# Layer 0 of a two-layer gated cross-attention kernel: the top-12 mask after exp on VectorE in the even steps, ahead of exp on GpSimd in the odd ones

## The chip, the core and the metric

The kernel runs on one core of one Trainium2 chip. The metric is the device time of the whole launch in microseconds (us), lower is better. TensorE is called PE in the profile, VectorE is DVE, ScalarE is ACT, GpSimd is POOL, and SyncE, which only issues DMAs, is SP. Each engine works through its own queue of instructions in order; engines wait for each other on semaphores alone.

## The reference, cut to what matters

Two transformer layers run over eight sequences of 512 tokens, with a context of 120 keys. Only the attention of layer 0 is touched:

```python
rel = einsum('bhqd,bhkd->bhqk', q, k) * scale          # 16 heads, 512 queries, 120 keys
top_rel = top_k(rel, 12)[0]
threshold = top_rel[..., -1:]                          # the 12th largest of the 120
attn = softmax(where(rel < threshold, -inf, rel))
out = einsum('bhqk,bhkd->bhqd', attn, v)
```

After it come the output projection, a gated residual, a layer norm, and a GELU feed-forward of 2048 hidden features. Layer 1 (a different attention and a ternary feed-forward) follows.

## The kernel before

**Turns and stations.** `layer0` works in nine turns. Turn b runs the attention of sequence b together with the feed-forward of sequence c = b - 1; the first turn (called turn 0 here) has attention alone, the last one feed-forward alone, and the seven between, turns 1 to 7, have both. A turn is a list of 43 stations k. Every engine has its own function that walks over the stations in the same order and issues what falls to it, so the order of work on an engine is fixed by hand. With r = k - 15, the attention runs in 16 steps i = 0 to 15, four heads by 128 queries each. Matrix products are made of three fp16 products (high by high, high by low, low by high).

**One step i, before.** PE makes the scores in bank `bS` at station r = i - 2 (line 551). ACT copies them to `sc[i % 5]` (line 403). DVE, one station ahead of the softmax, at r = i - 1, finds the threshold: MAX8 (line 759), MATCH_REPLACE8 (line 763), MAX8 (line 766), four of each, one per head; the third result `top2` holds the 12th largest. At r = i POOL runs `cut(i)`: it first waits for the threshold (`top_done`) and for PE's transposes of step i - 2 (`pt_ps`, since `ex` has two buffers), then issues four TENSOR_SCALAR (line 321: a huge negative number where the score is under the threshold) and one TENSOR_TENSOR over all four heads (line 325: add the scores). At r = i + 1 ACT scales the row maximum (line 409) and runs four exps on `ex` that also add up the row (line 415; each comes with an ACTIVATION_READ_ACCUMULATOR). At r = i + 2 PE transposes the four heads into bank `bP` (line 561; it waits for `e_done(i)`, and for `pt_copy(i - 1)` as there is one `bP`); ACT then copies them to `pt` (line 424), and at r = i + 3 PE multiplies by the values (line 571).

**What else lies in these stations.** Once in four stations DVE normalises the output of 128 queries (lines 741, 746), splits it (771), adds the residual (777) and takes statistics. From the feed-forward, PE has a quarter of a down projection, 12 products of 128x512, after the attention work at stations r = 1, 2, 3, 4, 6, 7, 8, 10, 11, 12, 14, 15 and 18 (`DOWN_AT`), none at 5, 9 and 13, though 9 and 13 have the output projection; DVE has `hidden_low` (line 791, a TENSOR_TENSOR) and `w2_low` (line 811, a SCALAR_TENSOR_TENSOR), both with two inputs in SBUF, at r up to 4. At station r = 1 DVE's order is `hidden_low(15)`, the threshold of step 2, `w2_low`. SP's queue (loads) and the DMAs on ACT's are not touched.

Of the kernel before, what the change touches and what calls it, by code (L numbers as in the profile page):

```python
# [7 lines left out]
ALU = mybir.AluOpType  # L8
ACT = mybir.ActivationFunctionType
# [19 lines left out]
HG = 4  # L29
NG = H // HG  # L30
# [30 lines left out]
ZROWS = 96  # L61
ROPE_T = 12
BLOCKED = float(2.0 ** 100)


class Signal:
# [28 lines left out]
def wait(eng, s, b, n):  # L95

    eng.wait_ge(s.sem, s.at(b, n))


def layer0(nc, io):  # L100
# [6 lines left out]
    with ExitStack() as ctx:  # L107
# [105 lines left out]
        dv = sig("dv", DVE_LINKS)  # L213

        rstd_done = sig("rstd_done", 2 * NT)
        pen_done, cut_done = sig("pen_done", STEPS), sig("cut_done", STEPS)
        x_out = sig("x_out", 16)

        block = ctx.enter_context(nc.Block())
# [65 lines left out]
        @block.gpsimd  # L285
        def _(pool):
            prime(pool, [rstd_done, pen_done, cut_done])
            for dst, src in ((gates[:, 0:2], io["g_xattn"]), (gates[:, 2:4], io["g_ffn"]),):
                pool.dma_start(dst, src.partition_broadcast(P)).then_inc(s_const, 16)
            pool.dma_start(hp[0][0:1, :], io["L0_xattn_bo"].partition_broadcast(1)).then_inc(s_const, 16)  # L290
            pool.dma_start(hp[0][64:65, :], io["L0_xattn_bv"].partition_broadcast(1)).then_inc(s_const, 16)
            pool.dma_start(bq[:], io["L0_xattn_bq"]).then_inc(s_const, 16)
            pool.dma_start(bk[:], io["L0_xattn_bk"]).then_inc(s_const, 16)
            nc.gpsimd.memset(ident[:], 0.0).then_inc(s_id0, 1)
            nc.gpsimd.memset(kb[0][:], 0.0).then_inc(s_id0, 1)
            nc.gpsimd.memset(kb[1][:], 0.0).then_inc(s_id0, 1)
            nc.gpsimd.memset(half[:], -0.5).then_inc(s_id0, 1)
            nc.gpsimd.memset(upper[:], 0.0).then_inc(s_id0, 1)
            nc.gpsimd.memset(lower[:], 0.0).then_inc(s_id0, 1)
            nc.gpsimd.memset(bow[:], 0.0).then_inc(s_id0, 1)  # L300
            nc.gpsimd.memset(b2w[:], 0.0).then_inc(s_id0, 1)
            pool.wait_ge(s_id0, 8)
            nc.gpsimd.memset(upper[0:64, :], 1.0).then_inc(s_id0, 1)
            pool.wait_ge(s_id0, 9)
            nc.gpsimd.memset(lower[64:P, :], 1.0).then_inc(s_id0, 1)
            pool.wait_ge(s_id0, 10)
            nc.gpsimd.affine_select(out=ident[:], in_=ident[:], compare_op=ALU.not_equal, fill=1.0, base=0,
                                    pattern=[[-1, P]], channel_multiplier=1).then_inc(s_setup, 1)

            def turn(b, c, nxt):  # L310
                def power(n):
                    wait(pool, var_done, b, n + 1)
                    nc.gpsimd.tensor_tensor(rstd[:, n:n + 1], vare[:, n:n + 1], half[:], ALU.pow).then_inc(rstd_done.sem, 1)  # L313

                def cut(i):
                    wait(pool, top_done, b, i + 1)
                    if i >= 2:
                        wait(pool, pt_ps, b, i - 1)
                    pool.nop(nofuse=True)
                    for j in range(HG):  # L320
                        ins = nc.gpsimd.tensor_scalar(ex[i % 2][:, j, :], sc[i % NSC][:, j, :],  # L321
                                                      top2[i % NSC][:, j, TOP - 9:TOP - 8], LOWEST, ALU.is_lt, ALU.mult)
                    ins.then_inc(pen_done.sem, 1)
                    wait(pool, pen_done, b, i + 1)
                    nc.gpsimd.tensor_tensor(ex[i % 2][:], ex[i % 2][:], sc[i % NSC][:], ALU.add).then_inc(cut_done.sem, 1)  # L325

                if b is not None:
                    for k in range(STATIONS):
                        r = k - REAR
                        if k < NT:  # L330
                            power(k)
                        if 0 <= r < STEPS:
                            cut(r)
                        if (r - RES_AT) % 4 == 0 and 0 <= (r - RES_AT) // 4 < NT:
                            power(NT + (r - RES_AT) // 4)

            turns(pool, turn)

        @block.scalar
        def _(act):  # L340
# [11 lines left out]
            def turn(b, c, nxt):  # L352
# [40 lines left out]
                def attention(k):  # L393
# [5 lines left out]
                    if 0 <= s < STEPS:  # L399
                        wait(act, s_ps, b, s + 1)  # L400
                        if s >= NSC:
                            wait(act, cut_done, b, s - NSC + 1)
                        nc.scalar.activation(sc[s % NSC][:], four(bS[:, 0:HG * KEYS]), ACT.Copy).then_inc(s_copy.sem, 1)  # L403
                    if 1 <= r <= STEPS:
                        i = r - 1
                        wait(act, max_done, b, i + 1)
                        if i >= 2:
                            wait(act, e_done, b, i - 1)
                        nc.scalar.activation(nb[:, i % 2, :].unsqueeze(2), top1[i % NSC][:, :, 0:1], ACT.Copy, scale=-EXP0)\
                            .then_inc(nb_done.sem, 1)  # L410
                        wait(act, nb_done, b, i + 1)
                        wait(act, cut_done, b, i + 1)
                        for j in range(HG):
                            h = i % NG * HG + j
                            ins = nc.scalar.activation(ex[i % 2][:, j, :], ex[i % 2][:, j, :], ACT.Exp,  # L415
                                                       bias=nb[:, i % 2, j:j + 1], scale=EXP0,
                                                       accum_out=rsum[:, i // NG, h:h + 1])
                        ins.then_inc(e_done.sem, 1)
                    if 2 <= r < STEPS + 2:
                        i = r - 2  # L420
# [55 lines left out]
        def _(pe):  # L476
# [13 lines left out]
            def turn(b, c, nxt):  # L490
# [47 lines left out]
                def attention(k_):  # L538
# [13 lines left out]
                                lambda h: kb[h][:, g].rearrange("p h n -> p (h n)"), 0, 1).then_inc(s_ps.sem, 1)  # L552
                    if 2 <= r < STEPS + 2:
                        i = r - 2
                        wait(pe, e_done, b, i + 1)
                        if i:
                            wait(pe, pt_copy, b, i)
                        else:
# [81 lines left out]
        def _(dve):  # L640
            vec = nc.vector
            chain = Chain(dv.sem)
            prime(dve, [cx_lo, k_full, k_lo, v_done, q_lo, x_lo, var_done, xn_done, top_done, o_norm, ao_lo,
                        res1, res2, w1_lo, w2_lo, h_lo, max_done, b2_lo, dv])
            dve.wait_ge(s_const, 96)
            vec.tensor_scalar(bq[:], bq[:], WS, None, ALU.mult).then_inc(s_bias, 1)
            vec.tensor_scalar(bk[:], bk[:], WS, None, ALU.mult).then_inc(s_bias, 1)
# [16 lines left out]
            def turn(b, c, nxt):  # L664
# [59 lines left out]
                def attention(k):  # L724
# [13 lines left out]
                    if r % 4 == 3 and 0 <= (r - 7) // 4 < NT:  # L738
                        t = (r - 7) // 4
                        wait(dve, e_done, b, NG * (t + 1))  # L740
                        i = chain.add(vec.reciprocal(rinv[:, t, :], rsum[:, t, :]))
                        after(i)
                        wait(dve, o_ps, b, NG * (t + 1))
# [6 lines left out]
                    if 0 <= s < STEPS:  # L750
# [2 lines left out]
                            wait(dve, k_lo, b, 1)  # L753
                        hold(s_copy, s + 1)
                        if s >= NSC:
                            hold(cut_done, s - NSC + 1)
                            hold(nb_done, s - NSC + 1)
                        for j in range(HG):
                            ins = vec.max(top1[s % NSC][:, j, :], sc[s % NSC][:, j, :])
# [5 lines left out]
                        for j in range(HG):  # L765
                            ins = vec.max(top2[s % NSC][:, j, :], rep[:, j, :])  # L766
                        ins.then_inc(top_done.sem, 1)
                    if (r - AO_T) % 4 == 0 and 0 <= (r - AO_T) // 4 < NT:
                        t = (r - AO_T) // 4
                        wait(dve, ao_hi, b, t + 1)  # L770
# [1112 lines left out]
```

## Time and profile before

| | |
|---|---|
| median of 3 runs | 3014.2 us (3013.12 to 3018.76) |
| the profiled execution | 3012.48 us; its span 3010.7 us |
| mean granted TensorE clock | 0.947 of full speed (1.00 is 2.4 GHz, 0.50 is 1.2 GHz) |
| a turn with both halves | 160.5 us (turn 2: first cut 390.42, that of turn 3: 550.96) |
| POOL, one cut | 4 x 0.687 us and 1.20 us, 128 cuts |

The profile's busy time of PE counts pipelined products by their latency, so what tells whether PE stands is the idle time in brackets in its timeline. A timeline row is: start, duration, engine, line, operation, output tile <- input tiles, shape, count; in brackets the idle time ahead of it and who ended it. Rows with a count are runs of equal instructions. A row's duration includes pipeline latency; the distance from start to start is what an instruction takes from its engine.

### The profile page before, as it was taken

How to read it: one execution, taken by the hardware profiler on the slowest of the kernel's cores; microseconds unless marked ns; L12 is line 12 of the kernel's file. 1: busy time of each engine (PE TensorE's matmuls, PEld its weight loads, DVE VectorE, ACT ScalarE, POOL GpSimd, SP SyncE). 2: the span in 40 equal slices, each digit the busy share in tenths (PEclk: the TensorE clock that was granted, in tenths of full speed). 3: DMA queues.
4: the chain of work that ended last, by engine and by line, in shares of the span. 5: the costliest groups of instructions: out<-in, count | busy, mean ns of one | idle time of the engine just before them, and what ended most of it. 6: DMA issues, size and time to landing. Idle time of an engine off the chain costs nothing. (4 is left out here: it accounts for less than half of the span.)

```text
span 3010.7 us, 45293 instructions
## 1 busy us (share of the span) xinstructions
PE 2602.1 (86%) x15456; PEld 1476.2 (49%) x15456; DVE 1780.0 (59%) x4630; ACT 1523.5 (51%) x4179; POOL 769.1 (26%) x980
## 2 busy tenths in 40 slices
PE   3789999999999999992388989989899898998988
PEld 1545455554545464541255464544645446454453
DVE  3668585867676766752365464654646556465552
ACT  2556474746474656552654363533535345353452
POOL 1808071625445361700010100201002020020200
PEclk8699999999999999996599999999999999999999
DMA  2030313122131404044200000000000000000000
GB/s 84 1 123 22 113 45 101 58 87 71 64 95 35 124 15 127 14 133 155 72 1 18 15 1 18 15 18 15 1 18 15 18 15 9 10 15 18 15 1 14
DMA packets 66964, 134.85 MB, mean 45 GB/s; under 512 B 8137, under 2 KB 9161, under 8 KB 64688
## 3 DMA queue, kind: packets, MB, share of 16 engines
q1 hardware_dynamic: 62032, 123.23, 12.9%
q10 hardware_dynamic: 4224, 8.39, 0.8%
q8 instruction: 125, 2.05, 0.3%
q14 instruction: 103, 0.84, 0.1%
q0 software_dynamic: 480, 0.34, 0.1%
HBM read 106.77 MB, written 16.78 MB: 41 GB/s over the span
## 5 line engine op out<-in xcount | busy, mean ns | idle before, releaser
L321 POOL TENSOR_SCALAR ex<-sc,top 128x120 f32<-128x120 f32 x512 | 358.5, 716 | 354.4 <-DVE top L766 324.5
L415 ACT ACTIVATE ex<-ex,nb 128x120 f32<-128x120 f32 x512 | 195.6, 383 | 78.1 <-POOL ex L325 76.2
L1210 POOL TENSOR_TENSOR l_rstd<-l_vare,l_half 128x1 f32<-128x1 f32 x64 | 40.8, 638 | 623.9 <-DVE l_vare L1647 623.9
L482 PE MATMUL bM<-w2xh,hxh 128*128 128x512 f16 x512 | 197.8, 386 | 0.0
L1350 ACT ACTIVATE l_ex<-l_sc,l_nb 128x120 f32<-128x120 f32 x512 | 195.7, 383 | 4.1
L483 PE MATMUL bM<-w2xl,hxh 128*128 128x512 f16 x512 | 197.4, 386 | 0.0
L484 PE MATMUL bM<-w2xh,hxl 128*128 128x512 f16 x512 | 196.6, 384 | 0.0
L325 POOL TENSOR_TENSOR ex<-ex,sc 128x480 f32<-128x480 f32 x128 | 157.9, 1234 | 10.7
L1318 ACT ACTIVATE l_qkth<-l_bT 128x512 f16<-128x512 f32 x128 | 76.4, 597 | 144.9 <-PE l_bT L1529 144.9
L561 PE MATMUL bP<-ident,ex 128*120 128x128 f32 x512 | 86.4, 296 | 57.9 <-ACT pt L424 29.3
L403 ACT ACTIVATE sc<-bS 128x480 f32<-128x480 f32 x128 | 72.7, 568 | 124.3 <-PE bS L484 124.0
L763 DVE MATCH_REPLACE8 rep<-top,sc 128x120 f32<-128x120 f32 x512 | 131.2, 268 | 0.0
L313 POOL TENSOR_TENSOR rstd<-vare,half 128x1 f32<-128x1 f32 x64 | 41.3, 646 | 350.6 <-DVE vare L681 350.6
L791 DVE TENSOR_TENSOR hxl<-hp,hxh 128x512 f16<-128x512 f32 x128 | 93.9, 734 | 56.1 <-ACT hxh L379 56.1
L1299 ACT ACTIVATE l_rl<-l_bW,l_fsc 128x512 f32<-128x512 f32 x64 | 44.0, 687 | 159.4 <-PE l_bW L1461 159.4
L1380 PE MATMUL l_bW<-l_owh,l_aoth 128*128 128x512 f16 x256 | 97.7, 382 | 31.1 <-DVE l_xr L1819 31.1
L1802 DVE TENSOR_TENSOR l_sc<-l_bS,l_pen 128x480 f32<-128x480 f32 x128 | 83.5, 652 | 64.4 <-PE l_bS L1382 64.4
L1727 DVE CAST l_hx1h<-l_rl 128x512 f16<-128x512 f32 x64 | 27.3, 427 | 159.3 <-ACT l_rl L1301 159.3
L1299 ACT ACTIVATE l_rl<-l_bS,l_fsc 128x512 f32<-128x512 f32 x64 | 44.0, 687 | 146.1 <-PE l_bS L1461 146.1
L1744 DVE TENSOR_TENSOR l_qktl<-l_bT,l_qkth 128x512 f16<-128x512 f32 x128 | 88.1, 688 | 47.8 <-ACT l_qkth L1318 46.0
L1727 DVE CAST l_hx0h<-l_rl 128x512 f16<-128x512 f32 x64 | 34.1, 534 | 138.9 <-ACT l_rl L1301 138.9
L766 DVE MAX8 top<-rep 128x8 f32<-128x120 f32 x512 | 107.8, 273 | 14.0 <-DVE rep L763 0.9
(432 smaller groups left out, 7919.4 us busy)
## 6 DMA issues: line engine op xcount, KB each, us to landing
w1r<-w SPq DMA_DIRECT2D x128, 256.0 KB, 2.7
w2r<-w SPq DMA_DIRECT2D x128, 256.0 KB, 2.7
xin<-x SPq DMA_DIRECT2D x8, 1024.0 KB, 5.7
xb<-xr SPq DMA_DIRECT2D x8, 1024.0 KB, 4.8
mid<-xb ACTq DMA_DIRECT2D x8, 1024.0 KB, 4.4
l_xin<-mid SPq DMA_DIRECT2D x8, 1024.0 KB, 5.6
out<-l_xo SPq DMA_DIRECT2D x8, 1024.0 KB, 4.3
l_xo<-L_ffn_w_fc SPq DMA_DIRECT2D x2, 1024.0 KB, 6.7
```

Of the source, the lines that this page charges most:

```text
L321: ins = nc.gpsimd.tensor_scalar(ex[i % 2][:, j, :], sc[i % NSC][:, j, :], top2[i % NSC][:, j, TOP - 9:TOP - 8], LOWEST, ALU.is_lt, ALU.mult)
L325: nc.gpsimd.tensor_tensor(ex[i % 2][:], ex[i % 2][:], sc[i % NSC][:], ALU.add).then_inc(cut_done.sem, 1)
L415: ins = nc.scalar.activation(ex[i % 2][:, j, :], ex[i % 2][:, j, :], ACT.Exp, bias=nb[:, i % 2, j:j + 1], scale=EXP0, accum_out=rsum[:, i ...
L482: mm(out, lhs(0), rhs(0), start=(k == 0), stop=False)
L483: mm(out, lhs(0), rhs(1), start=False, stop=False)
L484: return mm(out, lhs(1), rhs(0), start=False, stop=(k == n - 1))
L763: ins = vec.match_replace(rep[:, j, :], top1[s % NSC][:, j, :], sc[s % NSC][:, j, :], LOWEST)
L766: ins = vec.max(top2[s % NSC][:, j, :], rep[:, j, :])
L791: vec.tensor_tensor(hx[1][:, m, :], hp[m % 2][:], hx[0][:, m, :], ALU.subtract).then_inc(h_lo.sem, 1)
L1350: ins = nc.scalar.activation(ex[i % 2][:, j, :], sc[i % 3][:, j, :], ACT.Exp, bias=nb[:, i % 2, j:j + 1], scale=EXP1, accum_out=rsum[:, i ...
L1380: mm(out, lhs(0), rhs(0), start=(k == 0), stop=False)
L1744: vec.tensor_tensor(qkt[1][:, hs, :], four(bT[0][:]), qkt[0][:, hs, :], ALU.subtract).then_inc(qt_lo.sem, 1)
```

## The change

Steps with odd i stay as they are. In the eight even steps POOL does nothing. ACT's exps read `sc` itself, write `ex`, and give no row sums; before them ACT now waits for PE's transposes of step i - 2, as POOL did. DVE then masks: four SCALAR_TENSOR_TENSOR, `ex = (sc >= threshold) * ex`, each with the row sum as accumulator output. These stand in DVE's queue at station r = i + 1, behind the threshold search of step i + 2, and wait for `e_done(i)`. PE's transposes of an even step wait for the new signal `mask_done` in place of `e_done`. The reuse of `sc` is released by `mask_done` for even steps. No DMA is added, removed or moved.

```diff
+def on_pool(i):
+    return i % 2 == 1
+def cuts(n):
+    return sum(on_pool(i) for i in range(n))
+def masks(n):
+    return n - cuts(n)
...
-        pen_done, cut_done = sig("pen_done", STEPS), sig("cut_done", STEPS)
+        pen_done, cut_done = sig("pen_done", cuts(STEPS)), sig("cut_done", cuts(STEPS))
+        mask_done = sig("mask_done", masks(STEPS))
...
-                        if 0 <= r < STEPS:
+                        if 0 <= r < STEPS and on_pool(r):
                             cut(r)
...
                         if s >= NSC:
-                            wait(act, cut_done, b, s - NSC + 1)
+                            if on_pool(s - NSC):
+                                wait(act, cut_done, b, cuts(s - NSC + 1))
+                            else:
+                                wait(act, mask_done, b, masks(s - NSC + 1))
...
+                        if on_pool(i):
+                            wait(act, cut_done, b, cuts(i + 1))
...
+                        else:
+                            if i >= 2:
+                                wait(act, pt_ps, b, i - 1)
+                            for j in range(HG):
+                                ins = nc.scalar.activation(ex[i % 2][:, j, :], sc[i % NSC][:, j, :], ACT.Exp,
+                                                           bias=nb[:, i % 2, j:j + 1], scale=EXP0)
                         ins.then_inc(e_done.sem, 1)
...
-                        wait(pe, e_done, b, i + 1)
+                        if on_pool(i):
+                            wait(pe, e_done, b, i + 1)
+                        else:
+                            wait(pe, mask_done, b, masks(i + 1))
...
+                        if masks(NG * (t + 1)):
+                            wait(dve, mask_done, b, masks(NG * (t + 1)))
                         i = chain.add(vec.reciprocal(rinv[:, t, :], rsum[:, t, :]))
...
                         ins.then_inc(top_done.sem, 1)
+                    i = r - 1
+                    if 0 <= i < STEPS and not on_pool(i):
+                        wait(dve, e_done, b, i + 1)
+                        wait(dve, top_done, b, i + 1)
+                        for j in range(HG):
+                            h = i % NG * HG + j
+                            ins = vec.scalar_tensor_tensor(ex[i % 2][:, j, :], sc[i % NSC][:, j, :],
+                                                           top2[i % NSC][:, j, TOP - 9:TOP - 8], ex[i % 2][:, j, :],
+                                                           ALU.is_ge, ALU.mult, accum_out=rsum[:, i // NG, h:h + 1])
+                        ins.then_inc(mask_done.sem, 1)
```

## Rows read from the trace of the kernel before

**Rows 1.** The page, part 1: busy us, share of span, instructions.
```profile
PE 2602.1 (86%) x15456; PEld 1476.2 (49%) x15456; DVE 1780.0 (59%) x4630; ACT 1523.5 (51%) x4179; POOL 769.1 (26%) x980
```

**Rows 2.** Timeline of PE in turn 2.
```profile
398.24 1.11 PE L561 MATMUL bP<-ident,ex 128*120 128x128 f32 x4 [3.46 <-ACT ex L415]
...
408.04 0.60 PE L561 MATMUL bP<-ident,ex 128*120 128x128 f32 x4
...
412.49 0.60 PE L561 MATMUL bP<-ident,ex 128*120 128x128 f32 x4
...
415.63 0.62 PE L561 MATMUL bP<-ident,ex 128*120 128x128 f32 x4 [1.12 <-ACT pt L424]
...
448.39 0.60 PE L561 MATMUL bP<-ident,ex 128*120 128x128 f32 x4
...
452.45 0.60 PE L561 MATMUL bP<-ident,ex 128*120 128x128 f32 x4
...
456.76 0.60 PE L561 MATMUL bP<-ident,ex 128*120 128x128 f32 x4
...
464.08 0.62 PE L561 MATMUL bP<-ident,ex 128*120 128x128 f32 x4 [1.59 <-ACT pt L424]
...
493.35 0.38 PE L482 MATMUL bM<-xtbh,w1x0h 128*128 128x512 f16 x1 [2.16 <-DVE xb L796]
```

**Rows 3.** Timeline of DVE in turn 2.
```profile
390.17 0.67 DVE L791 TENSOR_TENSOR hxl<-hp,hxh 128x512 f16<-128x512 f32 x1
390.76 0.68 DVE L811 SCALAR_TENSOR_TENSOR w2xl<-w2r,w2xh 128x512 f16<-128x512 f32 x1
391.36 0.83 DVE L759 MAX8 top<-sc 128x8 f32<-128x120 f32 x4
...
394.26 1.48 DVE L791 TENSOR_TENSOR hxl<-hp,hxh 128x512 f16<-128x512 f32 x1
395.66 0.83 DVE L759 MAX8 top<-sc 128x8 f32<-128x120 f32 x4
...
411.70 1.62 DVE L811 SCALAR_TENSOR_TENSOR w2xl<-w2r,w2xh 128x512 f16<-128x512 f32 x1
413.24 0.83 DVE L759 MAX8 top<-sc 128x8 f32<-128x120 f32 x4
```

**Rows 4.** Timeline of POOL in turn 2.
```profile
390.42 3.49 POOL L321 TENSOR_SCALAR ex<-sc,top 128x120 f32<-128x120 f32 x4 [42.82 <-DVE top L766]
...
394.00 1.19 POOL L325 TENSOR_TENSOR ex<-ex,sc 128x480 f32<-128x480 f32 x1
395.17 3.12 POOL L321 TENSOR_SCALAR ex<-sc,top 128x120 f32<-128x120 f32 x4
...
408.80 2.68 POOL L321 TENSOR_SCALAR ex<-sc,top 128x120 f32<-128x120 f32 x4 [0.47 <-PE bP L561]
411.57 1.20 POOL L325 TENSOR_TENSOR ex<-ex,sc 128x480 f32<-128x480 f32 x1
413.25 2.68 POOL L321 TENSOR_SCALAR ex<-sc,top 128x120 f32<-128x120 f32 x4 [0.48 <-PE bP L561]
...
457.68 2.77 POOL L321 TENSOR_SCALAR ex<-sc,top 128x120 f32<-128x120 f32 x4
```

**Rows 5.** Timeline of ACT in turn 2: the scores' copy and the exps of one step.
```profile
412.69 0.57 ACT L403 ACTIVATE sc<-bS 128x480 f32<-128x480 f32 x1 [1.13 <-PE bS L484]
...
413.39 0.39 ACT L415 ACTIVATE ex<-ex,nb 128x120 f32<-128x120 f32 x1
413.69 0.19 ACT L415 ACTIVATION_READ_ACCUMULATOR ex<-ex,nb 128x1 f32 x1
413.78 0.38 ACT L415 ACTIVATE ex<-ex,nb 128x120 f32<-128x120 f32 x1
```

**Rows 6.** Busy time by stretch: us, PE, PEld, DVE, ACT, POOL; granted clock; DMA.
```profile
398.20:401.70 3.50, 3.46 (x11) 1.76 (x12) 3.30 (x14) 3.09 (x13) 3.42 (x5) 0.51 0.10 28
415.60:418.00 2.40, 2.37 (x18) 1.80 (x19) 2.30 (x16) 1.14 (x6) 2.32 (x4) 1.00 0.00 0
464.00:468.00 4.00, 3.92 (x25) 2.54 (x26) 0.69 (x1) 1.01 (x2) 0.00 (x0) 1.00 0.02 4
493.80:497.20 3.40, 3.40 (x10) 1.20 (x9) 2.23 (x5) 2.28 (x3) 0.93 (x1) 0.50 0.88 310
...
430.00:445.00 15.00, 15.00 (x97) 9.68 (x96) 14.07 (x68) 9.49 (x38) 13.19 (x18) 1.00 0.00 1
```

**Rows 7.** Timeline of POOL in turn 0, two cuts in a row.
```profile
87.33 2.68 POOL L321 TENSOR_SCALAR ex<-sc,top 128x120 f32<-128x120 f32 x4
...
91.27 2.68 POOL L321 TENSOR_SCALAR ex<-sc,top 128x120 f32<-128x120 f32 x4
```

More of the change, by code:

```diff
@@ L323, in cut @@
                     ins.then_inc(pen_done.sem, 1)
-                    wait(pool, pen_done, b, i + 1)
+                    wait(pool, pen_done, b, cuts(i + 1))
                     nc.gpsimd.tensor_tensor(ex[i % 2][:], ex[i % 2][:], sc[i % NSC][:], ALU.add).then_inc(cut_done.sem, 1)
@@ L411, in attention @@
                         wait(act, nb_done, b, i + 1)
[L412 to L417, printed above, removed]
+                        if on_pool(i):
+                            wait(act, cut_done, b, cuts(i + 1))
+                            for j in range(HG):
+                                h = i % NG * HG + j
+                                ins = nc.scalar.activation(ex[i % 2][:, j, :], ex[i % 2][:, j, :], ACT.Exp,
+                                                           bias=nb[:, i % 2, j:j + 1], scale=EXP0,
+                                                           accum_out=rsum[:, i // NG, h:h + 1])
+                        else:
[4 more added lines that the diff above has]
+                                                           bias=nb[:, i % 2, j:j + 1], scale=EXP0)
                         ins.then_inc(e_done.sem, 1)
@@ L755, in attention @@
                         if s >= NSC:
-                            hold(cut_done, s - NSC + 1)
+                            if on_pool(s - NSC):
+                                hold(cut_done, cuts(s - NSC + 1))
+                            else:
+                                hold(mask_done, masks(s - NSC + 1))
                             hold(nb_done, s - NSC + 1)
@@ L767, in attention @@
                         ins.then_inc(top_done.sem, 1)
+                    i = r - 1
+                    if 0 <= i < STEPS and not on_pool(i):
+                        wait(dve, e_done, b, i + 1)
+                        wait(dve, top_done, b, i + 1)
+                        for j in range(HG):
+                            h = i % NG * HG + j
+                            ins = vec.scalar_tensor_tensor(ex[i % 2][:, j, :], sc[i % NSC][:, j, :],
+                                                           top2[i % NSC][:, j, TOP - 9:TOP - 8], ex[i % 2][:, j, :],
+                                                           ALU.is_ge, ALU.mult, accum_out=rsum[:, i // NG, h:h + 1])
+                        ins.then_inc(mask_done.sem, 1)
                     if (r - AO_T) % 4 == 0 and 0 <= (r - AO_T) // 4 < NT:
```

2 lines of the change are left out of this document (1 added, 1 removed).

## The prediction, made before the changed kernel ran

> **What bounds the kernel now.** I read the page first, then the timelines of PE, DVE, POOL and ACT through one turn, since a share of busy time says nothing of a stage. On the page PE is busy 86% of the span and POOL 26% [rows 1]. POOL being the slowest engine per instruction in this attention, the reader might expect it to set the pace. The timeline of PE says otherwise: in turns 1 to 7 PE is idle in few places. Step 0's transposes wait 3.46 us, those of step 4 1.12, those of step 15 1.59 [rows 2]; from 415.63 to 464.08 no row of PE has an idle time. The transposes of steps 2 and 3 start 4.45 us apart (408.04, 412.49 [rows 2]) with PE back to back. So PE is the bound of turns 1 to 7: what the change saves on POOL and ACT is worth only what it takes out of those three gaps, and whatever makes an even step's transposes late is paid in full, seven times. In turn 0 there is no feed-forward, and there POOL sets the pace: 3.94 us a step (87.33 to 91.27 [rows 7]).
>
> Two more things must be seen. A DVE instruction with two SBUF inputs and a POOL instruction don't run side by side here. Line 811 takes 0.60 us from start to start when POOL rests (390.76 to 391.36 [rows 3]), but 1.54 when it meets a TENSOR_TENSOR (411.70 to 413.24 [rows 3], POOL 411.57 to 412.77 [rows 4]): it ran after POOL had ended. The other way, the cut at 390.42 took 3.49 instead of 2.68, because lines 791 and 811 were running [rows 3, 4]. MAX8, with one input, isn't touched. And a pause of PE can cost more than itself: after the gap of 3.46 the granted clock is 0.51 for 3.5 us, the lower of its two levels (1.2 GHz), and four transposes take 1.11 us instead of 0.60; after the gap of 2.16 at 493.35 it is 0.50 for 3.4 us; after the gaps of 1.12 and 1.59 it is 1.00 [rows 2, 6].
>
> **What is removed.** 64 of 128 cuts: 256 TENSOR_SCALAR of some 0.67 us and 64 TENSOR_TENSOR of 1.20, 250 us of POOL; and 256 accumulator reads on ACT, some 0.1 us each from start to start (413.39, read 413.69, next exp 413.78 [rows 5]). Neither bounds turns 1 to 7, so I cost both at nothing there.
>
> **What is added.** 64 masks of four SCALAR_TENSOR_TENSOR with accumulator output. The trace has none with this shape or this output on DVE. Nearest rows: four MAX8 on the same 128x120 take 0.83 us together, 0.19 from start to start [rows 3]; the accumulator read of ACT shows 0.19 and costs about 0.1 from start to start [rows 5]. Lower end 0.19 each, upper 0.19 + 0.19; I take 0.33, so 1.3 us for an undisturbed mask and 0.17 for its end and the semaphore. The Trainium skill, "Vector Engine (DVE) Microarchitecture Reference", section "Points that are easy to get wrong", says that this form runs at half rate with two SBUF sources other than bf16. Line 811 has two such sources, fp32 and fp16, and passes 512 elements in 0.60 us, less per element than MAX8 with its 120 in 0.19 [rows 3], so the row speaks against it; by the rule a mask would be some 0.5 us longer and the sum about 20 us higher.
>
> **The new wait, and what queues behind it.** DVE now stands at `e_done(i)` with the next threshold searches behind it, and PE's transposes behind the mask. The exps of step i start 0.90 after the transposes of step i - 1 (412.49; copy 412.69, exps 413.39 [rows 2, 5]), so `e_done` comes at about +2.2. At +0.76 (412.49 to 413.25, 408.04 to 408.80 [rows 2, 4]) POOL starts the odd cut i + 1, since it too waited for those transposes. Its four TENSOR_SCALAR take to about +3.45, its TENSOR_TENSOR +3.5 to +4.7. The mask thus always meets the cut. Three outcomes: DVE keeps its turn through four instructions (as lines 791 and 811 did together against a waiting POOL [rows 3, 4]), the transposes start at +4.2; they alternate one by one (the accumulator reads between them leave a pause that 791 to 811 lacked), +5.6; one POOL instruction gets in between, +4.8. I take the middle one, as no row decides, and keep the ends.
>
> Then, per turn of the seven, against PE's spacing before:
>
> - Step 0. DVE ends `hidden_low` at 394.86, as POOL's first cut no longer slows it (it was 395.66, after the row of 1.48 us that met the TENSOR_TENSOR of 394.00 [rows 3, 4]), and the search of step 2 takes 2.90 (391.36 to 394.26 [rows 3]), to 397.76. The cut of step 1, which starts once `hidden_low` lets it, has its TENSOR_TENSOR from about 397.5 to 398.7, and the mask runs after it: 398.6 + 1.3 + 0.17 = 400.05 instead of 398.24. So +1.8; +0.5 if mask and POOL didn't meet. The direct exp is early, but it is not last any more: the search of step 2 is.
> - Steps 2, 6 and 8, taken alike: 4.8 - 4.45 = +0.35 each (0 to 1.15).
> - Step 4, which has no down projection ahead of it: before 3.14 (412.49 to 415.63), now 4.8, so +1.65. PE's gap there becomes 2.8 us, longer than the 2.16 after which the granted clock was 0.50, so +1.7 more (3.5 us at half the clock [rows 2, 6]). Ends +0.55 and +4.1.
> - Step 10: DVE is busy 14.07 of the 15 us from 430 [rows 6]; the mask of step 8 pushes the search of step 12, so that the mask of step 10 arrives within the TENSOR_TENSOR of cut 11: +1.5 (0.2 to 1.5).
> - Step 12: before 4.06 (448.39 to 452.45 [rows 2]), now 4.8: +0.75 (0 to 1.5).
> - Steps 14 and 15: the cut of step 15 still can't start before PE's transposes of step 13 (456.76, cut 457.68 [rows 2, 4]), so the 1.59 gap stays; a mask in its way costs +0.4 (-0.3 to +0.8).
>
> Sum 1.8 + 1.05 + 3.35 + 1.5 + 0.75 + 0.4 = 8.85 us a turn, 62 for seven. Turn 0: POOL's 7.88 a pair of steps falls away, but the odd loop (transposes 1.2 at the low clock and the way to POOL, cut 4.0, a mask met 0.8, exps 1.6, copy 0.6) needs about 8.3: +3 (-8 if DVE alone set the pace, +5). Together +65 on the profiled execution's 3012.5 us, 3077.5; that execution lies 1.7 under the median of the runs, so 3079 as a time.
>
> **The rivals.**
>
> - *DVE keeps the port.* Step 0 costs 1.8, step 4 1.05 and no low clock, step 10 1.5, step 15 0.8, the others nothing: 5.15 a turn, 36 and 2 in turn 0: 3052. For it: POOL waited through two DVE instructions [rows 3, 4]. Against: those had no accumulator read between them.
> - *One by one.* 1.8 + 3.45 + 4.15 + 1.5 + 1.5 + 0.45 = 12.85 a turn, 90 + 5: 3109. For it: the cut at 395.17 was 0.44 long because a DVE instruction that had waited went first [rows 3, 4], so who waits is served next. The Trainium skill, "SBUF — State Buffer", section "Who interferes with whom", says the pair of ports is given to whichever instruction starts first, for that whole instruction; by that rule masks and cuts take turns. The rows agree for one instruction against one.
> - *They hardly meet* (the 120-element instructions hold the port too briefly to matter): step 0 +1.0, step 4 +0.55, the rest near nothing, 1.45 a turn, turn 0 nothing: 3024.
> - *Faster: POOL was the pace after all.* Where the cuts of odd steps are ready early, step 15's gap closes, 7 x 1.6 = 11, and turn 0 goes at DVE's pace, 8; with step 0 at +0.5 seven times that is -15.5: 2999. It decides if cut 15 is over by 460, which asks that it starts before 456; against it the wait for the transposes of step 13 at 456.76 [rows 2], which stays.
>
> **How the numbers follow.** Chances: one instruction in between 0.34, one by one 0.28, port kept 0.20, hardly meet 0.10, faster 0.08. The likeliest gives 3079. The range leaves out the faster case and what lies beyond alternation: 3022 to 3114. A measurement of this kernel can tell about 0.2%, 6 us, from no change; 3024 lies little beyond it, so a good half of that case goes to no change: slower 0.86, same 0.06, faster 0.08.
>
> **What would show it.** In the changed profile: PE's gap ahead of step 0's transposes near 5.3 us instead of 3.46, released by DVE; step 4's gap 2 to 4 us; new idle rows ahead of steps 2, 10 and 12; step 15's gap still 1.2 to 2.4. DVE's new SCALAR_TENSOR_TENSOR at 0.2 to 0.3 us when POOL rests and 0.6 to 1.4 when it doesn't, with four in a row telling which of the three outcomes holds. POOL's busy time falls by some 250 us and nothing comes of it. I would be wrong if PE's spacing of the even steps stays at 4.45, which would mean that masks fit between +2.2 and PE's need, or if the transposes of step 0 come no later than 398.2 in turn 2.

## The result and the profile after

The changed kernel takes 3069.1 us (median; 3065.45 to 3071.06) where the kernel before took 3013.7 in the same session: ratio 1.0179, 95% interval 1.0162 to 1.0197, 1.8% slower. The profiled execution took 3070.73 us, its span is 3068.9. The forecast was 3079, with 3022 to 3114 as its range.

The page, part 1 (busy us, share of the span, instructions), answers to [rows 1]:

```profile
PE 2641.7 (86%) x15456; PEld 1490.6 (49%) x15456; DVE 1848.7 (60%) x5142; ACT 1503.0 (49%) x3923; POOL 511.7 (17%) x660
```

GpSimd gave up 257 us and ScalarE 20; VectorE took on 69. PE's share stayed at 86% while the span grew by 58. What stalls is told by the timeline of PE in turn 2, against [rows 2] (start, duration, what, idle time ahead and who ended it; the transposes are now line 588, the mask line 806):

```profile
412.35 1.11 PE L588 MATMUL bP<-ident,ex 128*120 128x128 f32 x4 [4.98 <-DVE ex L806]
418.40 0.60 PE L588 MATMUL bP<-ident,ex 128*120 128x128 f32 x4
...
431.19 1.11 PE L588 MATMUL bP<-ident,ex 128*120 128x128 f32 x4 [1.87 <-DVE ex L806]
438.83 0.60 PE L588 MATMUL bP<-ident,ex 128*120 128x128 f32 x4
...
463.21 0.65 PE L588 MATMUL bP<-ident,ex 128*120 128x128 f32 x4 [0.85 <-DVE ex L806]
...
483.71 0.62 PE L588 MATMUL bP<-ident,ex 128*120 128x128 f32 x4 [1.43 <-ACT pt L448]
```

Three gaps end with the mask: step 0 (4.98, was 3.46), step 4 (1.87, was 1.12), step 10 (0.85, was none). The gap of step 15 is still there and still ends with the copy on ScalarE. Over the span the waits of PE's sequencer add up to this (waiter, what it waited for: us in total, times, longest):

```profile
PE bP L588 <- DVE ex L806: 65.6, 25, 5.0
PE bP L588 <- ACT pt L448: 14.6, 10, 3.0
```

Behind such gaps the clock tells the rest. Busy time by stretch in turn 2 (us, PE, PEld, DVE, ACT, POOL; then the granted clock), behind step 0, behind step 4, behind step 15, and at the start of the next feed-forward:

```profile
412.30:417.30 5.00, 4.95 (x14) 2.36 (x15) 4.69 (x23) 1.88 (x7) 0.00 (x0) 0.51 0.21 52
...
431.10:434.40 3.30, 3.21 (x14) 2.75 (x15) 3.06 (x20) 2.10 (x9) 1.09 (x1) 0.50 0.00 0
434.40:438.20 3.80, 3.80 (x11) 1.40 (x10) 3.20 (x17) 0.00 (x0) 0.00 (x0) 0.57 0.01 2
...
485.20:489.70 4.50, 4.50 (x16) 1.92 (x14) 0.02 (x1) 0.00 (x0) 0.00 (x0) 0.62 0.01 4
...
516.00:520.00 4.00, 4.00 (x20) 1.82 (x19) 3.11 (x7) 2.79 (x5) 0.93 (x1) 1.00 0.95 301
```

Before, a turn had the lower level (1.2 GHz) in two places, behind step 0 and behind the gap of 2.16 at the feed-forward's start [rows 6]. Now turn 2 has it in three, behind steps 0, 4 and 15, and no longer at the feed-forward. Turns 4, 5 and 7 are like it, turn 1 has it behind steps 0 and 4 and at the feed-forward. Turns 3 and 6 also have three, steps 0, 15 and the feed-forward, and there step 4 is spared although its gap is the same 1.87.

How masks and cuts meet is seen in VectorE's timeline of the masks of steps 0 and 14, to be read with the cuts below:

```profile
410.33 1.16 DVE L806 SCALAR_TENSOR_TENSOR ex<-sc,top,ex 128x120 f32<-128x120 f32 x1
411.42 0.08 DVE L806 DVE_READ_ACCUMULATOR ex<-sc,top,ex 128x1 f32 x1
411.42 0.33 DVE L806 SCALAR_TENSOR_TENSOR ex<-sc,top,ex 128x120 f32<-128x120 f32 x1
411.69 0.08 DVE L806 DVE_READ_ACCUMULATOR ex<-sc,top,ex 128x1 f32 x1
...
477.37 0.44 DVE L806 SCALAR_TENSOR_TENSOR ex<-sc,top,ex 128x120 f32<-128x120 f32 x1
...
477.74 0.33 DVE L806 SCALAR_TENSOR_TENSOR ex<-sc,top,ex 128x120 f32<-128x120 f32 x1
...
478.00 0.47 DVE L806 SCALAR_TENSOR_TENSOR ex<-sc,top,ex 128x120 f32<-128x120 f32 x1
```

The cuts of steps 1 and 15 on GpSimd, which answer to [rows 4]:

```profile
407.10 2.97 POOL L335 TENSOR_SCALAR ex<-sc,top 128x120 f32<-128x120 f32 x4 [46.91 <-DVE top L798]
410.15 1.20 POOL L339 TENSOR_TENSOR ex<-ex,sc 128x480 f32<-128x480 f32 x1
...
477.31 2.77 POOL L335 TENSOR_SCALAR ex<-sc,top 128x120 f32<-128x120 f32 x4
```

Undisturbed, a mask instruction takes 0.265 us from start to start (411.42 to 411.69), its accumulator read included. The first one of step 0 meets GpSimd's TENSOR_TENSOR and ends when that does. Those of step 14 run beside four TENSOR_SCALAR; two of the three shown are 0.11 and 0.14 us longer than 0.33, and the four TENSOR_SCALAR take 2.77 us together in place of 2.68: nobody waits a whole instruction.

The spacing of the transposes of a turn is the measure for all that follows. T(i) is the start of the four transposes of step i on PE; "turns 1 to 7" is the time from T(0) of turn 1 to T(15) of turn 7. Before, it is 1266.39 - 237.68 = 1028.7 us; after, 1319.89 - 244.06 = 1075.8. So 47.1 of the 58.2 us lie there; T(0) of turn 1 comes 6.4 later (of which 1.5 is its own step 0 and 4.9 turn 0), and 4.7 lie behind the last step, in parts that the change doesn't touch. The busy time of that stretch, before and after (us; PE, PEld, DVE, ACT, POOL; then the granted clock):

```profile
237.68:1266.39 1028.71, 967.25 (x5427) 543.75 (x5428) 736.00 (x2493) 614.51 (x1755) 477.58 (x602) 0.98 0.23 71
244.06:1319.89 1075.83, 994.92 (x5428) 554.25 (x5428) 791.66 (x2930) 594.47 (x1528) 253.80 (x325) 0.95 0.22 68
```

PE's idle time in it grows from 61.5 to 80.9 us, so longer gaps are 19.4 of the 47.1. In the rest PE is busy longer with the same instructions, as more of them run at the lower clock.

### The profile page after: what moved, and what is told of

Read it like the earlier page. It is cut to its first block and busy times, and to the rows that moved or that the text cites. A ratio compares the mean times of both kernels' runs of the same rounds, so it can differ in the third digit from the quotient of the medians.

```text
span 3068.9 us, 45254 instructions
## 1 busy us (share of the span) xinstructions
PE 2641.7 (86%) x15456; PEld 1490.6 (49%) x15456; DVE 1848.7 (60%) x5142; ACT 1503.0 (49%) x3923; POOL 511.7 (17%) x660
## 5 line engine op out<-in xcount | busy, mean ns | idle before, releaser
L335 POOL TENSOR_SCALAR ex<-sc,top 128x120 f32<-128x120 f32 x256 | 175.7, 703 | 607.4 <-DVE top L798 356.8
L506 PE MATMUL bM<-w2xh,hxh 128*128 128x512 f16 x512 | 205.0, 400 | 0.0
L507 PE MATMUL bM<-w2xl,hxh 128*128 128x512 f16 x512 | 204.2, 399 | 0.0
L508 PE MATMUL bM<-w2xh,hxl 128*128 128x512 f16 x512 | 202.9, 396 | 0.0
L433 ACT ACTIVATE ex<-ex,nb 128x120 f32<-128x120 f32 x256 | 97.8, 383 | 84.1 <-POOL ex L339 83.2
L588 PEld LDWEIGHTS bP<-ident,ex 128*120 128x120 f32 x512 | 67.0, 150 | 113.4 <-DVE ex L806 79.0
L806 DVE SCALAR_TENSOR_TENSOR ex<-sc,top,ex 128x120 f32<-128x120 f32 x256 | 94.6, 422 | 26.8 <-ACT ex L440 26.5
```

The source lines that it names most:

```text
L506: mm(out, lhs(0), rhs(0), start=(k == 0), stop=False)
L507: mm(out, lhs(0), rhs(1), start=False, stop=False)
L508: return mm(out, lhs(1), rhs(0), start=False, stop=(k == n - 1))
L588: ins = nc.tensor.transpose(bP[0:KEYS, j * P:(j + 1) * P], ex[i % 2][:, j, :], ident[:])
```

## The experiments

**Which masks cost.** Three runs took the edit apart, the third a control of the second: step 0 given back to GpSimd; the down projection of one station moved, so that PE has 2.6 us of products ahead of step 4; the same in the kernel before.

```diff
 def on_pool(i):
-    return i % 2 == 1
+    return i % 2 == 1 or i == 0
```

> Step 0 goes back to POOL, the other seven even steps stay masked on DVE. Theory (time is lost only where a mask ends after PE wants its transposes: steps 0, 4 and 10 of each turn): the gap ahead of step 0 returns to 3.46 us from 4.98, the stretch of low clock behind it from 5.0 to 3.5 us, so 2.2 us a turn seven times and some 2 us in turn 0: 3052. Rival (DVE's added load makes everything late, wherever it lies): one mask of eight less, 7 us: 3062.

Measured: 3058.68 us, ratio 1.0146 (1.0128 to 1.0165), turns 1 to 7 in 1064.7. Step 0's gap is 3.47 again. But only some 10 of the expected 17 us came back. In four turns step 2, now the first mask, took step 0's place: its transposes come 5.05 to 5.21 after those of step 1 in place of 4.45, with a gap of 0.44 to 0.60 that ends with the mask. In the other three the clock stays low behind step 0 as long as with the change, T(1) comes 6.42 to 6.61 behind T(0) where it was 5.26 in the mean before, and step 2 has no gap. What decides between the two was not settled. The cost of a step is not its own.

```diff
-DOWN_AT = [REAR + n for n in (1, 2, 3, 4, 6, 7, 8, 10, 11, 12, 14, 15, 18, 22, 24, 25)]
+DOWN_AT = [REAR + n for n in (1, 2, 3, 4, 5, 7, 8, 10, 11, 12, 14, 15, 18, 22, 24, 25)]
```

> The changed kernel with the quarter of a down projection of station r = 6 placed at r = 5, so that step 4 has PE work ahead of it and odd step 5 has the short station. Theory: step 4's gap of 1.87 us and the low clock behind it go (0.75 + 3.16 us a turn against the kernel before), step 5 gets a gap of about 1.1 with the clock at 1.00: 27 us less, 3042. Rival (the low clock there has another cause, or follows the short station): only the 0.75, 5 us, 3064, or nothing.

> The same placement in the kernel before, as a control. Theory: there the short station costs a gap of 1.1 us whichever step has it, so 3014 within 4 us. If the placement itself were a gain, this run shows how much of the gain of the changed kernel with it is not the change's.

Measured: with the change 3056.11 us, 1.0134 (1.0118 to 1.0149), turns 1 to 7 in 1062.0; in the kernel before 3016.86, 1.0006 (0.9995 to 1.0017), and 1028.7, as ever. With products ahead of it, step 4 has no gap and there is no low clock behind it in any turn, which shows that the bare station was what made it dear. Yet 13 us came back where 27 were expected (turns 1 to 7 are 13.9 shorter). The gap of 1.12 moved to step 5, as in the control, and step 6 now has a new one of 0.44: its mask (435.17) starts behind the search of step 8, and its last instruction meets GpSimd's TENSOR_TENSOR of 435.90 and takes 1.27 us.

**The collision with TENSOR_TENSOR.** GpSimd's TENSOR_TENSOR of an odd step waits for the mask of the step before:

```diff
                     wait(pool, pen_done, b, cuts(i + 1))
+                    wait(pool, mask_done, b, masks(i))
```

> POOL's TENSOR_TENSOR of odd step i waits until the mask of step i - 1 is done, so that no mask meets it; the four TENSOR_SCALAR may still run beside it. Theory (only the TENSOR_TENSOR holds a mask up, by 0.85 us in step 0 and 1.0 in step 10; TENSOR_SCALAR costs it 0.1 each): gap ahead of step 0 4.1 us, none ahead of step 10, 1.7 us a turn, 12 in all: 3057. Rival (masks and all POOL instructions take turns): step 10 keeps its gap, at most 3 us less: 3066.

Measured: 3050.04 us, 1.0113 (1.0098 to 1.0128), some 20 us less than the change (1.0179 - 1.0113 = 0.0066), where 12 were expected. PE's transposes of steps 0 and 4 in turn 2:

```profile
405.42 1.11 PE L589 MATMUL bP<-ident,ex 128*120 128x128 f32 x4 [4.15 <-DVE ex L807]
...
423.61 0.65 PE L589 MATMUL bP<-ident,ex 128*120 128x128 f32 x4 [2.24 <-DVE ex L807]
```

Step 0's gap falls to 4.15, so the collision was 0.83 of its 1.52, and step 10's vanishes. Step 4 keeps its gap, 2.24 or 2.25 in four turns and 1.87 to 2.13 in the other three: its mask meets no TENSOR_TENSOR, but it starts (422.42) 0.9 us behind the end of its exps, as the search of step 6 stands ahead of it, and ahead of that a `w2_low` that waits 0.90 us for ScalarE. So the collision is shown as one cause, and not the larger one.

**Where the mask stands in VectorE's queue.** I took the search of step i + 2 ahead of the mask for the main cause and moved the mask in front of it.

```diff
+                    i = r - 1
+                    if 0 <= i < STEPS and not on_pool(i):
+                        wait(dve, e_done, b, i + 1)
...
                     s = k - TOPK_AT
                     if 0 <= s < STEPS:
...
-                    i = r - 1
-                    if 0 <= i < STEPS and not on_pool(i):
-                        wait(dve, e_done, b, i + 1)
...
```

> The mask of every even step stands ahead of the threshold search of step i + 2 in DVE's queue instead of behind it. Theory (the place in the queue makes the masks late and brings them into POOL's TENSOR_TENSOR): the gap ahead of step 0 falls from 4.98 to about 1.6 us and the low clock behind it goes, 5 us a turn; step 4's gap falls to about 1.5, step 10's is gone or small: 6 to 9 us a turn, 3008 to 3027. Rival (DVE's load as such): no more than 10 us less than the changed kernel, 3059, since DVE does the same work.

> All even steps masked on DVE, each mask ahead of the search, and the quarter of the down projection at r = 5 in place of 6. Theory: against the mask-first kernel step 4's remaining gap of about 0.3 us more than before and any low clock behind it go: 5 to 20 us less than that one, about 3005. Rival: nothing, if with early masks step 4 was no loss any more.

Measured: 3070.69 us, 1.0184 (1.0169 to 1.0199), and with the moved down projection 3066.3, 1.0170 (1.0155 to 1.0185). The first missed its range by 44 us, the second its figure by 61, and the theory that the order in the queue is the main cause falls. PE's timeline of the first of the two in turn 2 shows why:

```profile
407.42 0.65 PE L588 MATMUL bP<-ident,ex 128*120 128x128 f32 x4 [1.57 <-DVE ex L784]
412.25 0.62 PE L588 MATMUL bP<-ident,ex 128*120 128x128 f32 x4 [0.98 <-ACT pt L448]
...
424.75 0.65 PE L588 MATMUL bP<-ident,ex 128*120 128x128 f32 x4 [1.55 <-DVE ex L784]
...
452.44 0.39 PE L506 MATMUL bM<-w2xh,hxh 128*128 128x512 f16 x1 [1.18 <-DVE xb L838]
...
458.51 0.39 PE L506 MATMUL bM<-w2xh,hxh 128*128 128x512 f16 x1 [0.97 <-DVE xb L838]
...
475.01 0.65 PE L588 MATMUL bP<-ident,ex 128*120 128x128 f32 x4 [0.93 <-DVE ex L784]
479.92 1.08 PE L588 MATMUL bP<-ident,ex 128*120 128x128 f32 x4 [2.97 <-ACT pt L448]
```

Step 0 did what was expected: its gap is 1.57 in place of 4.98. But where VectorE now stands still ahead of a mask until the exps are done (1.01 us ahead of that of step 8, to 442.70), all that is queued behind it is late, among it the feed-forward's residual (line 838), and PE, which needs its bank `bM` back, waits 1.18 and 0.97 us for that. Ahead of the mask of step 12 VectorE stands for 1.96 us; behind it come the searches of steps 14 and 15 and the statistics of a residual, for which GpSimd waits ahead of its last cut. That cut starts 3.4 us behind the transposes of step 13 in place of 0.9, and the gap of step 15 doubles from 1.43 to 2.97. One wait was exchanged for several others.

**Step 0 alone.** All other steps on GpSimd, the mask behind the search of step 2 in one run and ahead of it in the other:

```diff
 def on_pool(i):
-    return i % 2 == 1
+    return i > 0
```

> Of the change only step 0: its exp straight from the scores, its mask on DVE behind the search of step 2; all other steps as before on POOL. Theory: the gap ahead of step 0 is 4.98 us as with the whole change, 1.5 us and 0.7 of low clock a turn, so 3016 + 15 = 3031. Rival (step 0 is no loss by itself, the other masks are): 3016 or, as step 0's exp is early, less.

> The same with the mask of step 0 ahead of the search of step 2. Theory: step 0's transposes come 1.9 us earlier than in the kernel before, its gap is 1.6 us with no low clock behind it, 3.1 us a turn: 3016 - 22 = 2994. Rival (something behind step 0, the cut and exp of step 1, takes the gain back): 3010 to 3016.

Measured: behind the search 3041.13 us, 1.0089 (1.0074 to 1.0104), turns 1 to 7 in 1049.9; ahead of it 3028.51, 1.0045 (1.0028 to 1.0062), and 1043.6. So one mask of eight, in the place where the change puts it, makes half of the loss. As giving step 0 back returned only some 10 us, the prices of single masks don't add up. 3031 was expected, and 10 us more came: step 0's gap is 4.99, as expected, but in three turns of six the clock is also low behind step 15, whose gap of 1.61 is as before, and the stretch from T(15) to the next T(0) takes 97.0 to 98.4 us there and 96.2 in the others. Ahead of the search the mask was to gain 20 us and lost 13. Measured from the start of step 0's search, T(0) does come at 9.1 us in place of 11.0, but T(4) at 27.4 in place of 28.4, with a gap of 2.26 there and the lower clock behind it in six turns of seven:

```profile
403.91 0.65 PE L588 MATMUL bP<-ident,ex 128*120 128x128 f32 x4 [1.57 <-DVE ex L784]
...
422.27 1.08 PE L588 MATMUL bP<-ident,ex 128*120 128x128 f32 x4 [2.26 <-ACT pt L448]
```

The lines of that run around the first cuts, VectorE first:

```profile
406.67 0.67 DVE L853 SCALAR_TENSOR_TENSOR w2xl<-w2r,w2xh 128x512 f16<-128x512 f32 x1
...
410.16 1.56 DVE L853 SCALAR_TENSOR_TENSOR w2xl<-w2r,w2xh 128x512 f16<-128x512 f32 x1
...
414.54 1.57 DVE L853 SCALAR_TENSOR_TENSOR w2xl<-w2r,w2xh 128x512 f16<-128x512 f32 x1
```

and GpSimd's of the cuts of steps 2 to 4:

```profile
406.95 2.94 POOL L335 TENSOR_SCALAR ex<-sc,top 128x120 f32<-128x120 f32 x4 [0.56 <-DVE top L808]
409.98 1.20 POOL L339 TENSOR_TENSOR ex<-ex,sc 128x480 f32<-128x480 f32 x1
411.15 3.12 POOL L335 TENSOR_SCALAR ex<-sc,top 128x120 f32<-128x120 f32 x4
414.36 1.20 POOL L339 TENSOR_TENSOR ex<-ex,sc 128x480 f32<-128x480 f32 x1
415.54 3.12 POOL L335 TENSOR_SCALAR ex<-sc,top 128x120 f32<-128x120 f32 x4
```

The cut of step 2 waits for its threshold, whose search stands behind the mask. From then on the two engines have fallen into step: `w2_low` (line 853) starts just after a TENSOR_TENSOR, waits for it, and then holds up the next TENSOR_SCALAR, so that a cut takes 4.39 us (411.15 to 415.54) in place of 3.95, just PE's own 4.45. GpSimd can't make up its delay before step 4.

The next two runs took `w2_low` out of those stations, by making the second feed-forward weights ready three stations earlier, alone and with the mask of step 0 ahead of the search:

```diff
-W2_LAG = 4
+W2_LAG = 1
...
-                        if m == NM + 4:
+                        if m == NM + W2_LAG:
```

> The kernel before with the conversion of the second feed-forward weights three stations earlier (W2_LAG 1 in place of 4), so that no 128x512 SCALAR_TENSOR_TENSOR (the line w2_low) stands between the threshold searches of steps 3 to 5. A control for the next run. Theory: in the kernel before, the cuts of steps 2 to 4 already wait for PE's transposes, so the attention steps keep their spacing (4.45, 4.45, 3.14 for steps 2, 3, 4): the time stays within 0.3% of before, unless the earlier loads of these weights hold up the feed-forward's first half, which would show as PE idle between the last transposes of a turn and the first of the next.

> Only step 0 masked on VectorE, its mask ahead of the search of step 2, and W2_LAG 1. Theory (VectorE's w2_low and GpSimd's TENSOR_TENSOR have fallen into step: each waits a whole instruction for the other, w2_low takes 1.56 us and each cut 4.39 in place of 3.97, so that GpSimd arrives late at step 4): without w2_low there the cuts take 3.9 to 4.0 us, step 4's gap goes back from 2.26 to about 1.1 us with no low clock behind it, and what is left is the 1.9 us saved ahead of step 0: 10 to 14 us less than the control with W2_LAG 1. Rival (the mask's 1.3 us ahead of the search of step 2 is what makes steps 2 to 4 late, whatever VectorE does afterwards): step 4's gap stays near 2.2 us and the time is 10 to 15 us above the control, as it was above the kernel before without this edit.

Measured: the control 3032.47 us, 1.0051 (1.0034 to 1.0068), with the mask 3031.22, 1.0044 (1.0029 to 1.0059). Neither theory holds whole. The collisions are gone, the cuts take 3.95:

```profile
412.58 2.95 POOL L335 TENSOR_SCALAR ex<-sc,top 128x120 f32<-128x120 f32 x4 [0.75 <-DVE top L808]
...
416.80 2.69 POOL L335 TENSOR_SCALAR ex<-sc,top 128x120 f32<-128x120 f32 x4
...
420.75 2.69 POOL L335 TENSOR_SCALAR ex<-sc,top 128x120 f32<-128x120 f32 x4
```

and step 4's gap in turn 2 is 1.41 where the control has 1.36, with the lower clock behind it in three turns in place of six. That part of the theory is shown. But the gain of step 0 isn't kept either: in turn 2, from the start of the first search, the mask brings T(0) 1.9 us forward (10.97 to 9.09), T(1) 0.7 (14.66 to 13.92), T(2) 0.2 (19.13 to 18.91) and T(4) 0.15 (26.96 to 26.81). Steps 1 and 2 wait for searches and cuts that begin no sooner, the cut of step 2 for the search behind the mask (0.75). PE's gap was only moved from step 0 to steps 1, 2 and 4. As the control itself is 0.5% slower than before (its stretch from T(15) to the next T(0) is 96.1 to 98.0 in place of 94.7), this is no version to keep.

**Which steps, or how many.** If places decide and not numbers, the odd steps can be masked as well, and step 15 alone should gain: there PE waits for a cut, while VectorE and ScalarE are idle and no search is queued.

```diff
 def on_pool(i):
-    return i % 2 == 1
+    return i % 2 == 0
```

> The other parity: GpSimd cuts the even steps, VectorE masks the odd ones, as many masks and as many cuts as in the change. Theory (what costs is which steps are masked, not how many: steps 0 and 4, which have nothing of PE's to hide them, are again cut as before, and step 15 gains): no loss at steps 0 and 4 and no low clock behind step 4, 1.5 us gained at step 15, up to 1 us lost at step 9 or 11 where VectorE is busy nearly all the time: between 12 us less and 5 us more than before. Rival (the number of masks is what costs, through VectorE's load and the ports that it shares with GpSimd): as the change, 40 to 60 us more.

```diff
 def on_pool(i):
-    return i % 2 == 1
+    return i != 15
```

> Only step 15 is masked on VectorE; all other steps are cut on GpSimd as before. In the trace of the kernel before, step 15 is where GpSimd sets the end: its cut can't start before the transposes of step 13, ScalarE is idle for 1.88 us ahead of its exps (to 461.83), VectorE for 3.87 (to 464.45), and PE waits 1.59 us ahead of the transposes (464.08). Theory (the mask pays where VectorE is idle, no search is queued behind it and the cut is what PE waits for): the exps start at about 459.95 and end at 461.2, the mask runs without a wait from 461.2 to 462.4, the transposes start at about 462.5: 1.5 us less a turn, seven or eight times, so 10 to 12 us less than before, 0.35 to 0.4%. Rival (the gap only moves: the output projection behind it, or the start of the feed-forward, is held by something else): the gap ahead of step 15 closes, the spacing to the next turn grows by as much, and the time is within 0.1% of before.

Measured, odd steps masked: 3031.92 us, 1.0023 (1.0014 to 1.0032), 2 us beyond the upper end expected, and far from the rival's 40 to 60. Turns 1 to 7 take 1028.8 us, as before to 0.1: the 56 masks of these turns cost nothing in sum, with losses and gains in it. PE in turn 2:

```profile
408.80 1.11 PE L588 MATMUL bP<-ident,ex 128*120 128x128 f32 x4 [3.47 <-ACT ex L433]
414.92 0.65 PE L588 MATMUL bP<-ident,ex 128*120 128x128 f32 x4 [0.77 <-DVE ex L806]
...
427.02 0.63 PE L588 MATMUL bP<-ident,ex 128*120 128x128 f32 x4 [1.13 <-ACT pt L448]
...
460.89 0.65 PE L588 MATMUL bP<-ident,ex 128*120 128x128 f32 x4 [0.72 <-DVE ex L806]
...
475.33 0.65 PE L588 MATMUL bP<-ident,ex 128*120 128x128 f32 x4 [0.30 <-DVE ex L806]
```

The gaps of steps 0 and 4 are as before, steps 1 and 11 have new ones of 0.77 and 0.72, step 15 gains 1.3. In the mean of the turns, T(1) comes 0.8 us later behind T(0) and T(11) 1.1 later behind T(9); T(15) comes 1.4 sooner behind T(14), and the next T(0) 0.8 sooner behind T(15), as the clock is low at the feed-forward's start in three turns of six and no longer in all. What is left is turn 0, where T(0) to T(15) grows from 62.3 to 68.8.

Only step 15 masked: 3004.44 us beside 3024.95 of the kernel before on the same chip, ratio 0.9939 (0.9925 to 0.9953), 0.6% faster than before. Turns 1 to 7 take 1010.5 us, 18 less. PE in turn 2:

```profile
458.34 0.60 PE L588 MATMUL bP<-ident,ex 128*120 128x128 f32 x4
460.24 0.65 PE L588 MATMUL bP<-ident,ex 128*120 128x128 f32 x4
...
489.64 0.38 PE L506 MATMUL bM<-xtbh,w1x0h 128*128 128x512 f16 x1 [2.16 <-DVE xb L838]
```

ScalarE's exps of step 15 and the first mask instruction on VectorE:

```profile
457.75 1.26 ACT L440 ACTIVATE ex<-sc,nb 128x120 f32<-128x120 f32 x4
```

```profile
459.04 0.34 DVE L806 SCALAR_TENSOR_TENSOR ex<-sc,top,ex 128x120 f32<-128x120 f32 x1 [0.69 <-ACT ex L440]
```

The exps need no cut and start 0.6 us ahead of T(14), where they started 1.2 behind it; VectorE is waiting when they end, and T(15) follows T(14) after 1.90 us in place of 3.48, in each of the seven turns: 11 us, as expected, and 1.2 more in turn 0. The rest I had not expected: the gap of 2.16 at the feed-forward's start is still there, but the clock behind it stays at the higher level in all six turns, and the stretch from T(15) to the next T(0) is 93.2 in five turns of six, where it was 94.7.

```profile
489.80:493.20 3.40, 3.40 (x17) 1.56 (x16) 2.23 (x5) 3.20 (x5) 0.74 (x1) 1.00 0.83 301
```

It answers to the row of 493.80 in [rows 6], which has 0.50. That closing step 15's gap keeps the clock up there is not shown: no trace of the kernel before was taken on the chip of these last two runs, where it takes 3024.95 us and not 3013.7.

Turns 1 to 7 in all runs, from the timelines of PE, each of one profiled execution, and the ratio to before, always to runs on the same chip:

| masked | mask in the queue | turns 1 to 7, us | ratio |
|---|---|---|---|
| none (before) | | 1028.7 | 1 |
| none, products ahead of step 4 | | 1028.7 | 1.0006 |
| none, second weights earlier | | 1041.4 | 1.0051 |
| even steps (the change) | behind the search | 1075.8 | 1.0179 |
| even without 0 | behind | 1064.7 | 1.0146 |
| even, products ahead of step 4 | behind | 1062.0 | 1.0134 |
| even, TENSOR_TENSOR after the mask | behind | 1058.4 | 1.0113 |
| even | ahead | 1080.8 | 1.0184 |
| even, products ahead of step 4 | ahead | 1076.1 | 1.0170 |
| 0 | behind | 1049.9 | 1.0089 |
| 0 | ahead | 1043.6 | 1.0045 |
| 0, second weights earlier | ahead | 1040.2 | 1.0044 |
| odd | behind | 1028.8 | 1.0023 |
| 15 | (no search left) | 1010.5 | 0.9939 |

## Why the prediction was right, and where it was not

The sign, the bound and the place were right: PE bounds turns 1 to 7, what GpSimd and ScalarE save there is worth nothing, and the dear places are step 0 and step 4. The total, 55 us by the medians where 65 were forecast, comes from terms of which several were off in both directions, and that it lands within 10 us is in part luck: the terms of the masks were some 4 us a turn too high, those of the clock 2 too low, and turn 0 and what lies behind the last step add 6.6 once that were not forecast. Means over the seven turns, from PE's spacing:

| term, us a turn | forecast | measured |
|---|---|---|
| step 0, the gap | +1.8 | +1.5 |
| longer low clock behind step 0 | 0 | +0.9 |
| steps 2, 6, 8 | +1.05 | 0 |
| step 4, the gap | +1.65 | +0.7 |
| low clock behind step 4 | +1.7 | +2.35 (+3.1 to 3.4 in five turns, 0 in two) |
| step 10 | +1.5 | +1.05 |
| step 12 | +0.75 | 0 |
| steps 14, 15 | +0.4 | -0.1 |
| from T(15) to the next T(0), without step 0 | 0 | +0.6 |
| turn 0, once | +3 | +4.9 |

The three terms of the clock (+0.9, +2.35 and, in the main, +0.6) are more than half of the loss; only one of them was forecast.

**Step 0** was derived as it happened: the search of step 2 is last (it ends at 410.33, and the mask starts there), the mask meets the TENSOR_TENSOR and the transposes follow. It is 0.3 less: the first of the four mask instructions ended together with the TENSOR_TENSOR, and the other three took 0.79 us, where 1.3 for all four were reckoned behind it. What I left out is that a longer gap also lengthens the stretch at the lower clock behind it.

**Three outcomes of mask against cut.** This is the step that failed. "One POOL instruction gets in between", at +4.8 behind the transposes of step i - 1, carried the terms of steps 2, 4, 6, 8 and 12. None of the three outcomes occurred: GpSimd's TENSOR_SCALAR delays a mask instruction by 0.14 us at most, so the transposes start at +3.9 (step 4: 427.30 to 431.19). That is what the rival "They hardly meet" said of these steps. It put the total at 3024, 45 us too low, as it had no clock behind step 4, nothing at step 10 and nothing in turn 0; its own terms, 1.0 and 0.55, also make 1.55 and not 1.45, and the 1.0 is nowhere derived (the working has 0.5 for a step 0 without a meeting). The mistake was to take the price of a meeting from lines 791 and 811 against GpSimd, where the partner was a TENSOR_TENSOR or they took 0.6 us themselves, and to carry it over to the 120-element instructions. Where a mask does meet a TENSOR_TENSOR (steps 0 and 10) it pays the whole price, and there the terms were near.

**Step 4** was right in kind: no products ahead of it, a gap, the lower clock behind it. The gap was put at 2.8 and is 1.87, by the step above; the price of the clock was put at 1.7 a turn and is 2.35 in the mean, because after this gap the granted clock is 0.50 from 431.1 to 437.7, 6.6 us where 3.5 were reckoned. So an error of -0.95 and one of +0.65 nearly cancelled.

**Rate and ports.** The Trainium skill, "Vector Engine (DVE) Microarchitecture Reference", section "Points that are easy to get wrong", would have the mask at half rate. The trace doesn't agree: a mask instruction's 0.265 us from start to start are about the 0.19 of a MAX8 over the same 120 elements and the 0.08 of the accumulator read, which leaves nothing for half rate. Line 811, which the prediction held against the rule, has no accumulator output and was the weaker row for it. The Trainium skill, "SBUF — State Buffer", section "Who interferes with whom", gives the ports to one engine for a whole instruction. The trace agrees for TENSOR_TENSOR (the mask of 410.33 runs 1.16 us, until it ends) and not for TENSOR_SCALAR, whose 0.69 us cost a mask instruction 0.14 at most.

**What would show it**: the gap of step 0 near 5.3 (4.98), that of step 15 at 1.2 to 2.4 (1.43), GpSimd's 250 us saved for nothing (257) came as written; the gap of step 4 at 2 to 4 (1.87) just missed; of the idle rows at steps 2, 10 and 12 only that of 10 came, and the spacing of steps 2, 6 and 8 stayed at 4.45 to 4.67, which I had named as a sign that I was wrong: masks fit between +2.2 and PE's need where PE has products.

**What the prediction saw and didn't use.** The rival "Faster" named the gap of step 15 as worth 7 x 1.6 = 11 us, and took it for closed only if cut 15 came early. The last experiment closes it by not cutting step 15, and finds those 11 us, and more that were not derived. The change masks the even steps, and so keeps the cut in the one place where the mask pays.

## What to carry to other kernels

A step moved to another engine must be priced where it stands: eight masks a turn cost 47 us in seven turns on the even steps and nothing on the odd ones, and a single one on the right step gained 18, of which 11 lie at that step and the rest in a clock that fell less often. Look for the steps where the bound engine has nothing else to do, and ask there which engine is last, which is idle, and what is queued behind the moved work. A gain at the head of a chain must be followed some steps on: of the 1.9 us that step 0 gained, 0.15 were left four steps later.

## What the runs showed of the hardware that I had not expected

- GpSimd's TENSOR_SCALAR (128x120, 0.69 us) and a VectorE SCALAR_TENSOR_TENSOR of 128x120 with two SBUF inputs run nearly side by side: the latter takes 0.33 to 0.48 us, alone 0.33. GpSimd's TENSOR_TENSOR (128x480, 1.20 us) stops the same instruction until its end (1.16 and 1.27 us).
- Two engines with queues of their own can lock into step over such a meeting: `w2_low` met a TENSOR_TENSOR station after station, 1.56 us in place of 0.60, and each cut was 0.44 us longer.
- The accumulator read on VectorE is a row of 0.08 us, but a mask instruction with it takes 0.265 us from start to start, 0.07 more than a MAX8 of the same 120 elements.
- The same gap doesn't always bring the lower clock. Behind 1.87 us at step 4 it came in five turns of seven; behind 2.16 at the feed-forward's start it came in six turns of six before, and in none of six with step 15 masked; behind 1.61 at step 15 it never came before, and came in some turns with step 0 alone masked. What decides it in each case was not settled; only that the stretches at the lower level went from two a turn to three with the change, and to one with step 15 masked.
